# A two-layer image kernel: later projections by chunks, attended rows by copies, last experts split

## What was changed

The second layer's queries, keys and values are projected for all 296 tokens, one 128-row chunk at a time, each into a bank of its own. The attended rows are copied by DMA from the layout by pairs (`osb`) to the layout by tiles (`arow`), four copies to a pair, and VectorE adds them from there; TensorE computes only the expert offsets, which become a step of their own. The last tile's experts 2 and 3 go to the side sum instead of 4 and 5, and its experts 6 and 7 are computed one at a time into two banks. `outputs` uses 37 instead of 64 rows for the first image of a pair. The lists of all engines are reordered.

```diff
-TILE_PAIRS = (((0, 2),), ((1, 2), (2, 0)), ((2, 3), (3, 1)))
-STEPS = (("tok", "e1", "e3", "side", "att"), ("tok", "e1", "att", "side", "e3"), ("tok", "e1", "att", "side", "e3"))
+TILE_PAIRS = ((0,), (1, 2), (2, 3))
+CUT = 32
+STEPS = (("tok", "off", "e1", "e3", "side", "att"), ("tok", "off", "e1", "att", "side", "e3"), ("tok", "off", "e2", "side", "att", "e3"))
+SIDE = ((0, 2), (0, 2), (0, 1))
...
-        place = sb("place", [LIVE, 3 * PW])
+        arow = sb("arow", [FULL, TILES, D])
...
+        LAST_TWO = (QX, PT)
...
+        LATER = {(1, 0): KX, (1, 1): TURN, (0, 0): QX, (0, 1): VX, (2, 0): KX, (2, 1): TURN}
...
+            def put_rows(p):
+
+                sp.wait_ge(o_made, PAIRS + p + 1)
+                for i in range(2):
+                    image = 2 * p + i
+                    t = max(k for k in range(TILES) if IMAGE0[k] <= image)
+                    r0 = S * (image - IMAGE0[t])
+                    for k0, k1 in ((0, CUT), (CUT, S)):
+                        sp.dma_start(arow[r0 + k0:r0 + k1, t, :], osb[AT * i + k0:AT * i + k1, p, :]).then_inc(in_att[t], 16)
+
+            def store(t):
                 sp.wait_ge(yn_made, t + 1)
                 sp.dma_start(a["out"][t, 0:LOADED[t], :], y[0:LOADED[t], t, :]).then_inc(in_out, 16)
+
+            put_rows(0)
+            put_rows(1)
+            put_rows(2)
+            store(0)
+            put_rows(3)
+            store(1)
+            store(2)
...
+            def queries_later(c):
+                act.wait_ge(s_ps, PAIRS)
+                act.wait_ge(q_ps, len(BATCHES) + c + 1)
+                col = C_BIAS + 6 + c
+                act.activation(qT[:, c, :], bank(LATER[0, c])[:, 0:NTOK], ACT.Identity, bias=cst[:, col:col + 1]).then_inc(q_sb, 1)
...
+            def values_later(c):
+                act.wait_ge(vT_ps, PAIRS)
+                act.wait_ge(v_ps, len(BATCHES) + c + 1)
+                dst = v3[:, c, :, :].rearrange("p i (b k) -> p i b k", k=S)
+                src = bank(LATER[2, c])[:, 0:NTOK].rearrange("p (i k) -> p i k", k=S)
+                col = C_BIAS + 6 + 2 * DC + c
+                act.activation(dst, src.unsqueeze(2).to_broadcast([P, B, KB, S]), ACT.Identity, bias=cst[:, col:col + 1]
+                               ).then_inc(v_sb, 1)
...
+            def project_later(j, c, read, signal):
+
+                to = LATER[j, c]
+                pe.wait_ge(in_wb, 16)
+                take(to, read, DC * len(BATCHES) + c + 1)
+                pe.wait_ge(tT_sb, TILES)
+                for i in range(DC):
+                    last = pe.matmul(bank(to)[:, 0:NTOK], wb[:, i, j * D + c * P:j * D + (c + 1) * P], tT[:, i, :],
+                                     start=(i == 0), stop=(i == DC - 1))
+                last.then_inc(signal, 1)
...
-            def attend(t):
+            def offsets(t):
 
                 m = ROWS[t]
                 pe.wait_ge(in_be, 16)
-                take(KX, acc_made[t], count_through(t, "att"))
+                take(KX, acc_made[t], count_through(t, "off"))
                 pe.wait_ge(cT_sb, t + 1)
-                pe.matmul(bank(KX)[0:m, 0:D], combT[:, t, 0:m], be[:, :], start=True, stop=False)
-                for p, skip in TILE_PAIRS[t]:
-                    pe.wait_ge(o_made, PAIRS + p + 1)
-                    last = pe.matmul(bank(KX)[0:m, 0:D], place[:, skip * S:skip * S + m], osb[:, p, :],
-                                     start=False, stop=(p == TILE_PAIRS[t][-1][0]))
-                last.then_inc(at_ps, 1)
+                pe.matmul(bank(KX)[0:m, 0:D], combT[:, t, 0:m], be[:, :], start=True, stop=True).then_inc(be_ps, 1)
...
+            def last_expert(k):
+
+                t, e = TILES - 1, E - 2 + k
+                m, n0, b = ROWS[t], ROW0[t], LAST_TWO[k]
+                take(b, acc_made[t], count_through(t, f"e{e // 2}") - 1 + k)
+                if k == 0:
+                    pe.wait_ge(tTlo_made, t + 1)
+                terms = [(x, w, i) for x, w in ((tT_hi, we_hi), (tT_hi, we_lo), (tT_lo, we_hi)) for i in range(DC)]
+                for j, (x, w, i) in enumerate(terms):
+                    last = pe.matmul(bank(b)[0:m, 0:D], x[:, i, n0:n0 + m], w[:, i, e * D:(e + 1) * D],
+                                     start=(j == 0), stop=(j == len(terms) - 1))
                 last.then_inc(ex_ps, 1)
...
@@ -759,9 +823,9 @@
             turn_pixels(2)
             turn_tokens(0)
             embed(2)
-            turn_tokens(1)
             keys_in(0)
             queries_in(0)
+            turn_tokens(1)
             values_in(0)
             turn_tokens(2)
             scores(0)
@@ -772,70 +836,71 @@
             scores(1)
             turn_probs(0)
             turn_values(1)
+            turn_values(2)
             outputs(0)
             scores(2)
-            turn_values(2)
             turn_outputs(0)
             turn_probs(1)
             project(0)
             outputs(1)
             scores(3)
             turn_probs(2)
+            turn_outputs(1)
             turn_values(3)
-            turn_outputs(1)
             outputs(2)
             turn_normed(0)
             turn_probs(3)
+            gates(0)
             turn_outputs(2)
-            keys_in(2)
-            gates(0)
             outputs(3)
             project(1)
-            values_in(2)
             turn_outputs(3)
-            queries_in(2)
+            experts(0, 0)
             project(2)
-            experts(0, 0)
             turn_normed(1)
             experts(0, 1)
             turn_weights(0)
             gates(1)
+            offsets(0)
             turn_normed(2)
+            experts(0, 2)
+            keys_later_in(0)
+            keys_later_in(1)
+            values_later_in(0)
+            queries_later_in(0)
+            queries_later_in(1)
+            values_later_in(1)
             scores(4)
             gates(2)
-            keys_in(3)
+            turn_weights(1)
             turn_values(4)
-            values_in(3)
+            turn_values(5)
+            scores(5)
             turn_probs(4)
-            queries_in(3)
-            experts(0, 2)
-            turn_values(5)
             turn_values(6)
-            scores(5)
+            turn_values(7)
             outputs(4)
+            scores(6)
+            turn_probs(5)
             experts(0, 3)
             experts(1, 0)
-            turn_probs(5)
-            scores(6)
-            turn_weights(1)
+            turn_probs(6)
             outputs(5)
+            scores(7)
+            offsets(1)
+            outputs(6)
             turn_weights(2)
-            attend(0)
             experts(1, 1)
-            turn_values(7)
-            turn_probs(6)
             experts(1, 2)
-            outputs(6)
-            scores(7)
-            attend(1)
+            turn_probs(7)
             experts(1, 3)
-            turn_probs(7)
             experts(2, 0)
+            offsets(2)
+            outputs(7)
             experts(2, 1)
             experts(2, 2)
-            outputs(7)
-            attend(2)
-            experts(2, 3)
+            last_expert(0)
+            last_expert(1)
...
             def spread_keys(b):
 
-                t0, t1, n0, n1, i0, i1 = batch_of(b)
-                dve.wait_ge(kT_sb, DC * (b + 1))
-                if b >= len(BATCHES):
-                    dve.wait_ge(s_ps, units_of(b))
+                if b < len(BATCHES):
+                    t0, t1, n0, n1, i0, i1 = batch_of(b)
+                    dve.wait_ge(kT_sb, DC * (b + 1))
+                else:
+                    i0, i1 = ((0, B // 2), (B // 2, B))[b % 2]
+                    n0, n1 = S * i0, S * i1
+                    dve.wait_ge(s_ps, i1 // 2)
...
+            def add_offsets(t):
+                m = ROWS[t]
+                src, dst = step_of(t, "off")
+                dve.wait_ge(be_ps, t + 1)
+                dve.tensor_tensor(dst, bank(KX)[0:m, 0:D], src, ALU.add).then_inc(acc_made[t], 1)
+
             def add_attended(t):
-                m = ROWS[t]
                 src, dst = step_of(t, "att")
-                dve.wait_ge(at_ps, t + 1)
-                dve.tensor_tensor(dst, bank(KX)[0:m, 0:D], src, ALU.add).then_inc(acc_made[t], 1)
+                dve.wait_ge(in_att[t], 16 * 2 * IN_TILE[t])
+                dve.tensor_tensor(dst, arow[0:ROWS[t], t, :], src, ALU.add).then_inc(acc_made[t], 1)
...
+                    if (t, pair) == (TILES - 1, E // 2 - 1):
+                        dve.wait_ge(ex_ps, 4 * t + pair + 1 + k)
+                        out = bank(LAST_TWO[k])[0:m, 0:D]
+                    else:
+                        if k == 0:
+                            dve.wait_ge(ex_ps, 4 * t + pair + 1)
+                        out = bank(EXPERT[pair % 2])[0:m, k * D:(k + 1) * D]
...
             block_values(1)
             divide(0)
+            block_values(2)
             less_max(2)
-            block_values(2)
             residual(0)
             divide(1)
             less_max(3)
             normed(0)
+            block_values(3)
```

(100 more changed lines are left out.)

83 lines of the change are left out of this document (40 added, 43 removed).

## The computation

```python
def attn(h):                          # first layer, h: (64, 37, 256)
    q, k, v = h @ Wq.T + bq, h @ Wk.T + bk, h @ Wv.T + bv   # 16 heads of 16
    p = softmax(einsum('bqhd,bkhd->bhqk', q / 4, k))
    return einsum('bhqk,bkhd->bqhd', p, v) @ Wo.T + bo

def ffn(x):                           # second layer
    q, k, v = split(x @ W_qkv + b_qkv)                      # 16 heads of 16
    attn_out = einsum('bhqk,bkhd->bqhd', softmax(einsum('bqhd,bkhd->bhqk', q, k) / 4), v)
    gate = softmax(x @ W_gate + b_gate)                     # 8 experts
    top_g, top_i = top_k(gate, 2)
    combine = sum(one_hot(top_i, 8) * top_g[..., None])
    moe = einsum('bsef,bse->bsf', einsum('bsd,edf->bsef', x, W_experts) + b_experts, combine)
    return attn_out + moe

h = layernorm(h + attn(h))
h = layernorm(h + ffn(h))
```

## Where the time went without the edit

| | |
|---|---|
| median of 3 runs | 95.71 us (95.63 to 100.61) |
| profiled execution | 95.35 us, span of the slowest core 93.8 us |
| spans of the eight cores | 91.9 to 93.8 us |
| TensorE busy | 83.8 us (89%), 707 matmuls |
| VectorE busy | 57.0 us (61%) |
| ScalarE busy | 41.0 us (44%) |
| GpSimd busy | 38.2 us (41%) |
| chain that ended last | TensorE 81%, VectorE 7% |

### One profiled run, no edit

The page is one execution under the profiler, slowest core; times in us unless marked ns, Lnnn a source line. Parts: engine busy times, 40 slices in busy tenths (PEclk is TensorE's granted clock), DMA queues, the critical chain, the costliest instruction groups (busy, mean ns, idle before and its releaser), DMA issues.

```text
span 93.8 us, 2352 instructions; the slowest of 8 cores (91.9 to 93.8 us)
## 1 busy us (share of the span) xinstructions
PE 83.8 (89%) x707; PEld 66.0 (70%) x707; DVE 57.0 (61%) x147; ACT 41.0 (44%) x102; POOL 38.2 (41%) x81
## 2 busy tenths in 40 slices
PE   3999898989999999979999999999999999999500
PEld 2775556878889878768996699877858767756200
DVE  3142348463753889794578788449774878442840
ACT  3200704482588976756351547761245322413000
POOL 3038034663367647322036543995313072066030
PEclk9999759999999999999999999999999999999996
DMA  0789999998300000000000000000000001000011
GB/s 8 152 159 275 265 271 354 362 334 322 157 9 3 0 7 0 0 0 7 0 0 0 0 7 3 0 0 0 7 0 0 0 7 30 5 3 0 3 49 49
DMA packets 2254, 6.68 MB, mean 71 GB/s; under 512 B 249, under 2 KB 1058, under 8 KB 2114
## 3 DMA queue, kind: packets, MB, share of 16 engines
q1 hardware_dynamic: 2242, 6.53, 24.0%
HBM read 6.22 MB, written 0.31 MB: 70 GB/s over the span
## 4 chain that ended last, share of the span: by engine, by line
PE 81%; DVE 7%; issue 5%; ACT 1%; POOL 1%; POOLq 1%; DVEq 0%; ACTq 0%
PE ps L743 18%; PE ps L630 13%; PE ps L593 11%; PE ps L750 7%; PE ps L691 5%; PE ps L665 5%; PE ps L677 5%; PE ps L651 4%; PE ps L702 3%; PE ps L728 3%; PE ps L725 2%; PE ps L601 2%; PE ps L585 2%; ACT xT L486 1%; PE ps L710 1%
## 5 line engine op out<-in xcount | busy, mean ns | idle before, releaser
L306 POOL TENSOR_TENSOR we_lo<-we,we_hi 128x512 fp32r<-128x512 f32 x8 | 10.0, 1274 | 5.7 <-ACT we_hi L448 5.7
L486 ACT ACTIVATE xT<-ps,cst 128x111 f32<-128x111 f32 (+1 forms) x18 | 6.2, 437 | 12.0 <-PE ps L574 12.0
L593 PE MATMUL ps<-wp,xT 128*111 128x256 f32 (+1 forms) x36 | 10.1, 439 | 1.1 <-ACT xT L486 1.1
L288 POOL TENSOR_SCALAR var_eps<-mv 111x1 f32<-111x1 f32 (+1 forms) x12 | 2.3, 189 | 19.5 <-DVE mv L852 8.2
L593 PEld LDWEIGHTS ps<-wp,xT 128*111 128x111 f32 (+1 forms) x36 | 6.5, 189 | 3.9 <-issue 3.0
L417 ACT ACTIVATE prob<-prob 101x592 f32<-101x592 f32 x8 | 5.6, 698 | 7.3 <-DVE prob L920 7.3
L743 PE MATMUL ps<-we_hi,tT_hi 128*111 128x512 f32 (+1 forms) x24 | 8.6, 440 | 0.1
L630 PE MATMUL ps<-tT,wb 128*128 128x74 f32 (+1 forms) x48 | 8.2, 314 | 0.0
L908 DVE TENSOR_TENSOR vbd<-ps,cst 111x512 f32<-111x512 f32 x8 | 5.4, 688 | 4.0 <-PE ps L651 4.0
L750 PE MATMUL ps<-idle 128*128 128x256 f32 x16 | 6.4, 585 | 1.6 <-DVE idle L1027 1.6
L691 PEld LDWEIGHTS ps<-vbd,pT 111*64 111x64 f32 (+2 forms) x192 | 6.2, 125 | 2.1 <-issue 1.8
(11 more groups left out here) (97 smaller groups left out, 158.9 us busy)
## 6 DMA issues: line engine op xcount, KB each, us to landing
we<-in_we SPq DMA_DIRECT2D x1, 2048.0 KB, 17.0
wp<-in_wp SPq DMA_DIRECT2D x2, 384.0 KB, 7.9
wa<-in_wa SPq DMA_DIRECT2D x1, 768.0 KB, 11.3
wb<-in_wb SPq DMA_DIRECT2D x1, 768.0 KB, 18.0
xt<-in_xt SPq DMA_DIRECT2D x2, 336.0 KB, 8.9
rows<-in_rows SPq DMA_DIRECT2D x1, 336.0 KB, 10.5
wa<-in_wa SPq DMA_DIRECT2D x1, 256.0 KB, 11.7
xt<-in_xt SPq DMA_DIRECT2D x1, 240.0 KB, 3.3
```

Of the source, the lines that this page charges most:

```text
L306: pool.tensor_tensor(we_lo[:, i, cut], we[:, i, cut], we_hi[:, i, cut].bitcast(F32), ALU.subtract).then_inc(welo_made, 1)
L486: act.activation(xT[t][:, f, :], bank(PIXELS[t][half])[:, k * m:(k + 1) * m], ACT.Identity, scale=cst[:, C_G + f:C_G + f + 1], bias=cst[:, ...
L593: last = pe.matmul(bank(EMBED[t])[0:ROWS[t], 0:D], xT[t][:, f, :], wp[:, f, :], start=False, stop=(f == FC - 1))
```

## A guess before measuring

TensorE was taken to bound the kernel from 55 us until its last matmul at 88.06 us. 95.7 - 4.0 (work leaving TensorE) + 0.3 (waits) + 0.5 (end) = 92.5 us, range 90.9 to 94.9; faster by over 2% at 0.72.

## Timing with the edit

Run time went up by 1.4%.

| | before | changed |
|---|---|---|
| median | 95.71 us (5 runs, 95.57 to 102.56) | 97.18 us (5 runs, 96.53 to 97.59) |
| ratio | | 1.0138, 95% interval 1.0073 to 1.0203 |
| profiled execution, its span | 95.35 us, 93.8 us | 96.53 us, 95.0 us |
| spans of the cores | 91.9 to 93.8 us | 93.2 to 95.0 us |
| TensorE busy | 83.8 us, 707 matmuls | 81.7 us, 679 matmuls |

What follows compares the result with a forecast made beforehand.

Steps and rivals of the forecast that it cites:

- TensorE's gain: TensorE's work over the whole kernel: 4.0 us leaves it, of which 0.3 us net comes back as waits.
- TensorE was to lose 4.0 us of work: Placing matmuls of the attended rows go, 2.8 us, and second-layer projections in one pass over 296 tokens save 1.2 us.
- The projections' 1.2 us: Second layer's queries, keys and values: six projections by batch cost 7.2 us, one pass per matrix 6.0 us in all.
- Idle of 0.3 us net was to come back: Second layer: scores 5 and outputs 6 wait some 0.5 us each, offset in part by experts moved behind them.
- 0.5 us paid for by the reordering: TensorE idle before the third tile's tokens, on which all later projections wait: 0.5 us, about paid for by reordering.
- The copy was to land in 1.8 us under the adds: Last tile: the attended rows' copy lands in about a store's 1.8 us and fits under the closing VectorE adds.
- The adds at the end were to cost 0.5 us: After the third expert product: six adds, 3.3 us against 1.4 us of TensorE; end trails by 1.8 instead of 1.2 us.
- The way given for the other side: Sixteen small copies land late, VectorE holds back maxima and frees banks late, TensorE starves before third tile's tokens: 96.8 us.

## Afterwards

### Why the prediction was wrong

Forecast was 92.5 us, 3.3% faster; measured 97.18 us, 1.4% slower. The main cause: the end behind TensorE grew by 1.6 us, because the last tile's attended rows now come by copies and their add stands, with others, ahead of the last two. TensorE got done only 1.5 us sooner at full clock, where the forecast counted on 3.7 us, and so at full clock nothing was gained (56.0 us against 55.9 us from the second pair's outputs in the first layer to the end). A stretch of half clock then added 1.0 us on four of eight cores. With the last tile's rows placed by matmuls again, together with its expert offsets, and the rest of the change kept, the kernel took 95.61 us, which is the time before (ratio 1.0012, 0.9988 to 1.0036). Three terms failed: TensorE's gain by 2.2 us, the end by 1.1 us, and the clock, which was put at nothing.

- **TensorE was to lose 4.0 us of work.** With the next point, the largest miss against the forecast. The placing matmuls did go (2.7 us in the chain). The projections' 1.2 us was right as a sum of durations (7.3 us before, 6.1 us now) and wrong as a saving: it counted the first tile's projections, 2.7 us, as if they lay on the path in full. They stood ahead of the third tile's first-layer projection, from whose end it takes 3.5 us or more to that tile's tokens. With them gone, that projection started only 0.5 us earlier. Put back as unused work, 1.6 us of their 2.7 us counted. All second-layer projections now stand behind the third tile's tokens, 6.1 us where 4.6 us had stood. With 64 columns of weights in `outputs` in both, the kernel by chunks took 97.23 us and the one by batches 95.54 us; summed over the stretches at full clock the chunks and their lists cost 0.6 us, and the rest of that difference isn't placed.
- **Idle of 0.3 us net was to come back.** Too little. TensorE's time without a matmul grew by 1.1 us ahead of the third tile's tokens, where the forecast had 0.5 us paid for by the reordering, and by 0.5 us from there to its last matmul. From the third tile's tokens to the last matmul, 35.0 us less 2.7 (placing) and 0.6 (the first tile's offsets, now ahead of it) plus 1.5 (projections) would be 33.2 us, and loading 37 instead of 64 columns of weights in `outputs` should save more; 33.9 us was measured.
- **The copy was to land in 1.8 us under the adds.** One copy's landing was sized right (1.84 us), but four are issued by one queue one after the other, and the three issues ahead of the last took 0.5 to 0.9 us each; so from the end of the division to the add it took 4.0 to 4.3 us, and VectorE stood idle for 0.7 to 1.1 us on the way out. With the last four copies taken from rows that were long done, the stretch from the last matmul to the end fell from 7.4 to 6.7 us and the time to 96.10 us. The Trainium skill, Trainium Kernel Development and Optimization, Key Constraints, says that issuing DMAs from several engines saves only the sequencer's issue time. Here that issue time is over 2 us of a path of 4 us, by the rows of the chain; no run here divided the issues.
- **The adds at the end were to cost 0.5 us.** Mis-sized. Without any wait for a copy they end 2.1 us behind TensorE against 1.2 us before, so 0.9 us: the six adds behind the third expert product took 3.6 us, where 3.3 was forecast, against 1.6 us of TensorE work, where 1.4 was. With the wait they ended 2.6 to 3.0 us behind it, where 1.8 us was forecast.
- **The clock stood nowhere in the forecast.** On four of eight cores TensorE ran at 1.2 instead of 2.4 GHz for 3.4 us from 44 us on, 1.0 us lost on each; in the profiled execution this made the slowest core 0.5 us later than the slowest core without it. In the kernel before, loading 37 instead of 64 columns of weights in `outputs` was enough to bring such stretches and to raise the median from 95.55 to 96.29 us; undoing it in the changed kernel left its time as it was (97.23 us). What lets the clock fall in the changed kernel is thus open; that one line alone doesn't explain it.
- **The way given for the other side**, late copies that hold up VectorE and TensorE starved ahead of the third tile's tokens, 96.8 us, was near in time. The copies were late and held up VectorE. TensorE was not starved by one long wait, the longest was 0.6 us, but short waits made 1.9 us there where 0.8 us had been. That VectorE held back the maxima and so TensorE isn't shown.

That copies and split are a gain for themselves isn't shown: with projections by batches and 64 columns of weights the kernel took 95.54 us, the time before. TensorE was done 1.3 us sooner and the end was 1.1 us longer.

### What to carry to other kernels

Work taken off the bounding engine counts only where that engine has nothing else to wait for; price the removed piece by what would run in its place, and not by its duration. A value that comes last should take the path with the shortest latency, even if it costs the bounding engine more: placing the last tile's rows by matmuls cost TensorE 1.1 us and took 2.1 us off the end, because VectorE still had other adds to do meanwhile. When several small copies feed one add, sum their issues on the queue, and look at all cores' clocks, since the slowest core sets the time.

### What the hardware showed that was not expected

- Half clock came in the middle of dense work. In the one-line variant of the kernel before, with weight loads of 37 columns in place of 64, TensorE was busy for 3.04 of the 4 us ahead of the fall, no wait was longer than 0.7 us, and the clock then was 0.62 over the next 4 us. The kernel before was busy for 3.48 and 3.31 of 4 us in the like stretch on two of its cores and stayed at full clock. The Trainium skill, TensorE: Matmul & The Clock Gate, Why this matters for your kernels, names idle gaps between bursts of matmuls as what brings the clock down in mid-kernel; these traces disagree in so far as there was no long gap.
- Which cores fall changes from run to run and core to core within one program, so a program with such a stretch spreads: 94.0 to 98.3 us over four runs with copies, split and narrow outputs but projections by batches, where the kernel before stayed mostly within 95.1 to 95.7 us.
- What a stretch of 3.4 us at half clock costs depends on where it falls: 1.0 us in the changed kernel, where TensorE has waits to absorb it, 1.4 us with the denser list of the kernel before, and 1.5 to 1.9 us where it fell on the dense projections.
- A copy inside SBUF of 32 rows of 1 KB or of 5 rows took its queue 0.5 to 0.9 us to issue, and the last of four took 1.84 us from its issue to its landing.
